# Counting edges per pair of nodes, 98 columns a matmul, in a graph network kernel

### What does this kernel compute?

```python
# 6250 nodes, 256 features, 200000 edges sorted by dst
def mean_aggregate(x, src, tgt, n):
    summed = segment_sum(x[src], tgt, n)
    count = segment_sum(ones(len(src)), tgt, n)
    return summed / maximum(count, 1.0)[:, None]

def sage(x, src, tgt, W_l, b, W_r):
    return mean_aggregate(x, src, tgt, len(x)) @ W_l + b + x @ W_r

xn = layernorm(x)
h = relu(sage(xn, src, dst, W1_l, b1, W1_r))
x = x + sage(h, src, dst, W2_l, b2, W2_r) + linear_attention_block(xn)
x = x + mixture_of_8_experts_top2(layernorm(x))
```

### Which lines change?

Destinations are counted in pairs. A tile has 64 pairs, each with its own window of 128 edges, and one matmul counts one pair: 98 columns (2 x 49) of the moving operand, into its own quarter of the group's 392 PSUM columns. The windows of pairs are found on the chip: for each tile of 128 groups a first gather brings 384 edges a group, VectorE counts how many lie ahead of each of the four pairs, and a second gather brings each pair's 128 edges. Keys are stored as halves, scaled by 1/1024. In layer 1 the one-hots are made in four blocks of 16 pairs, low and key one-hots of a block together, each block with buffers of its own.

```diff
-CHUNKS = 3
+QUADS = 4
+PN = GN // QUADS          # 2 nodes
+PC = PN * TILES           # 98 columns
+TP = GROUPS * QUADS       # 64 pairs a tile
+BLOCK = 16
+BLOCKS = TP // BLOCK      # 4
...
 # norm_phase, gpsimd: 12 gathers of 32 edges for each of 7 r, instead:
+            def find(r):
+                pool.wait_ge(n_at, 1)
+                if r >= 2:
+                    pool.wait_ge(n_pairs, r - 1)
+                pool.indirect_dma_start(group[r % 2][:].rearrange("p n c -> p (n c)"), None, flat,
+                                        bass.IndirectOffsetOnAxis(ap=group_at[:, r:r + 1], axis=1)).then_inc(n_groups[r % 2], 16)
+            def collect(r):
+                pool.wait_ge(n_pairs, r + 1)
+                for q in range(QUADS):
+                    pool.indirect_dma_start(keep["gathered"][:, r, q].rearrange("p n c -> p (n c)"), None, flat,
+                                            bass.IndirectOffsetOnAxis(ap=pair_at[:, r, q:q + 1], axis=1)).then_inc(n_gather, 16)
...
 # norm_phase, vector, at the start of each of 7 steps:
+            def starts(r):
+                dve.wait_ge(n_groups[r % 2], r // 2 * 16 + 16)
+                for q in range(QUADS):
+                    last = nc.vector.tensor_scalar(ahead[:, q, :], group[r % 2][:, :, 1], limit[:, r, q:q + 1], 0.0,
+                                                   ALU.is_lt, ALU.add, accum_out=first[:, r, q:q + 1])
...
 # layer1_phase
-    hot_key = sb("hot_key", [P, ONEHOTS, CHUNKS, GC], F16)
-    hot_lo = [sb(f"hot_lo{i}", [P, P, GROUPS * CHUNKS], F16) for i in range(2)]
+    hot_key = [sb(f"hot_key{i}", [P, BLOCK, PC], F16) for i in range(BLOCKS)]
+    hot_lo = [sb(f"hot_lo{i}", [P, P, BLOCK], F16) for i in range(BLOCKS)]
...
-    HEAD, LOOK, LOWS = 3, 7, 10
+    HEAD, LOOK = 1, 2
...
             def multiply(t, b, g):
-                pe.wait_ge(c_hot, t * GROUPS + (g + 1))
+                pe.wait_ge(c_hot, t * BLOCKS + (g * QUADS // BLOCK + 1))
                 pe.wait_ge(c_evac, t * GROUPS + (g + 1))
-                for c in range(CHUNKS):
-                    last = nc.tensor.matmul(pc[g % BANKS][:, 0:GC], hot_lo[b][:, :, g * CHUNKS + c],
-                                            hot_key[:, g % ONEHOTS, c, :], start=(c == 0), stop=(c == CHUNKS - 1))
+                for q in range(QUADS):
+                    k, i = divmod(g * QUADS + q, BLOCK)
+                    last = nc.tensor.matmul(pc[g % BANKS][:, q * PC:(q + 1) * PC], hot_lo[k][:, :, i], hot_key[k][:, i, :],
+                                            start=True, stop=True)
                 last.then_inc(c_group, 1)
...
+            def onehots(t, k, first=False):
+                if not first:
+                    dve.wait_ge(c_group, (t - 1) * GROUPS + (k + 1) * BLOCK // QUADS)
+                if k == 0:
+                    nc.vector.tensor_copy(key[:], keys[:, bass.ds(t * TP, TP)]).then_inc(c_keys, 1)
+                nc.vector.tensor_tensor(hot_lo[k][:], iota_lo[:],
+                                        lows[:, bass.ds(t * TP + k * BLOCK, BLOCK)].unsqueeze(1).to_broadcast([P, P, BLOCK]),
+                                        ALU.is_equal)
                 dve.wait_ge(c_keys, t + 1)
-            def onehots(t, g):
-                dve.wait_ge(c_group, t * GROUPS + (g + 1))
-                for c in range(CHUNKS):
-                    last = nc.vector.tensor_scalar(hot_key[:, g % ONEHOTS, c, :], iota_key[:], key[:, g, c:c + 1],
+                for i in range(BLOCK):
+                    last = nc.vector.tensor_scalar(hot_key[k][:, i, :], iota_key[:], key[:, k * BLOCK + i:k * BLOCK + i + 1],
                                                    None, ALU.is_equal)
                 last.then_inc(c_hot, 1)
...
             def step(t, b, first=False, last=False):
-                if not last:
-                    keys(t + 1)
-                for g in range(GROUPS):
-                    if g == HEAD and not first:
+                for k in range(BLOCKS):
+                    if k == HEAD and not first:
                         head(t - 1)
-                    if g == LOOK:
+                    if k == LOOK:
                         look(t, b)
-                    if g == LOWS and not last:
-
-                        lows(t + 2, b)
                     if not last:
-                        onehots(t + 1, g)
+                        onehots(t + 1, k)
                 if not first:
                     tail(t - 1)
```

More of the change, by code:

```diff
@@ L39 @@
 GROUPS = P // GN
-CHUNKS = 3
-GE = CHUNKS * P
-EROW = 32
-WROWS = GE // EROW
+GE = 3 * P
+QUADS = 4
+PN = GN // QUADS
+PC = PN * TILES
 GC = GN * TILES
+TP = GROUPS * QUADS
+BLOCK = 16
+BLOCKS = TP // BLOCK
 ROW = 400
@@ L61 @@
 LO_SCALE = 2048.0
-FAR = -1.0e6
-ONEHOTS = 4
+KS = 2.0 ** -10
+FAR = 1.0e6 * KS
 BANKS = 2
@@ L77, in program @@
         d = dict(
-            edges=dram("edges", [(N_EDGES + GE) // EROW, 2 * EROW], F32),
+            edges=dram("edges", [2 * (N_EDGES + GE) // P, P], F32),
             adj=dram("adj", [TILES, P, TILES * P // 4], I32),
@@ L120, in program @@
         with ExitStack() as graph:
-            keep["window"] = sb(graph, "window", [P, STILES, WROWS], I32)
+            keep["start"] = sb(graph, "start", [P, STILES], F32)
             run(edge_phase, t_in, keep)
[L123 to L126, removed]
+            keep["lo_all"] = sb(graph, "lo_all", [P, STILES, P, QUADS], F16)
+            keep["key_all"] = sb(graph, "key_all", [P, STILES, P, QUADS], F16)
+            keep["iota_key"] = sb(graph, "iota_key", [P, PC], F16)
+            keep["iota_lo"] = sb(graph, "iota_lo", [P, P, BLOCK], F16)
             keep["yh"] = sb(graph, "yh", [P, TILES, D + 2], F16)
@@ L135, in program @@
             with ExitStack() as windows:
-                keep["keybase"] = sb(windows, "keybase", [P, STILES * P, CHUNKS], F32)
-                keep["gathered"] = sb(windows, "gathered", [P, STILES, GE, 2], F32)
+                keep["keybase"] = sb(windows, "keybase", [P, P, QUADS], F32)
+                keep["gathered"] = sb(windows, "gathered", [P, STILES, QUADS, P, 2], F32)
                 run(norm_phase, t_in, keep)
@@ L165, in edge_phase @@
     pair = sb("pair", [EP, ELEN, 2], F32)
-    pad = sb("pad", [P, CHUNKS, 2], F32)
+    pad = sb("pad", [P, GE // P, 2], F32)
     first_i = sb("first_i", [1, ROWS], I32)
@@ L177, in edge_phase @@
     within = sb("within", [P, STILES], F32)
[L178 to L181, removed]
     spread = mem.enter_context(nc.psum_tensor("spread", [P, 512], F32))
@@ L224, in _ @@
             nc.gpsimd.memset(keep["ident"][:], 0.0).then_inc(e_const, 1)
-            nc.gpsimd.iota(steps[:], [[0, STILES], [1, WROWS]], base=0, channel_multiplier=0,
-                           allow_small_or_imprecise_dtypes=True).then_inc(e_const, 1)
             pool.wait_ge(e_const, 6)
@@ L233, in _ @@
                                         bass.IndirectOffsetOnAxis(ap=row_i[:, r:r + 1], axis=0)).then_inc(e_rows, 16)
-            pool.wait_ge(e_const, 8)
+            pool.wait_ge(e_const, 7)
             pool.wait_ge(e_rows, 16 * STILES)
@@ L277, in _ @@
             nc.vector.tensor_scalar(src_i[:], src_i[:], 7, None, ALU.logical_shift_right).then_inc(e_split, 1)
-            nc.vector.tensor_scalar(dst_i[:], dst_i[:], TILES, None, ALU.mult).then_inc(e_split, 1)
             nc.vector.tensor_copy(pair[:, :, 0], lo_i[:]).then_inc(e_split, 1)
+            dve.wait_ge(e_split, 3)
+            nc.vector.tensor_scalar(pair[:, :, 1], src_i[:], KS, None, ALU.mult).then_inc(e_split, 1)
             dve.wait_ge(e_split, 4)
-            nc.vector.tensor_tensor(pair[:, :, 1], src_i[:], dst_i[:], ALU.add).then_inc(e_split, 1)
+            nc.vector.scalar_tensor_tensor(pair[:, :, 1], dst_f[:, 0:ELEN], TILES * KS, pair[:, :, 1], ALU.mult, ALU.add)\
+              .then_inc(e_split, 1)
             dve.wait_ge(e_rows, 16 * STILES)
@@ L290, in _ @@
             dve.wait_ge(e_search, 5)
-            nc.vector.scalar_tensor_tensor(start_f[:], below[:], float(ROW), within[:], ALU.mult, ALU.add)\
+            nc.vector.scalar_tensor_tensor(keep["start"][:], below[:], float(ROW), within[:], ALU.mult, ALU.add)\
               .then_inc(e_search, 1)
             dve.wait_ge(e_search, 6)
[L294 to L304, removed]
 def norm_phase(nc, sem, mem, d, t_in, keep):
@@ L338, in norm_phase @@
     tmp = sb("tmp", [P, 2], F32)
+    group = [sb(f"group{i}", [P, GE, 2], F32) for i in range(2)]
+    group_at = sb("group_at", [P, STILES], I32)
+    limit = sb("limit", [P, STILES, QUADS], F32)
+    ahead = sb("ahead", [P, QUADS, GE], F32)
+    first = sb("first", [P, STILES, QUADS], F32)
+    pair_at = sb("pair_at", [P, STILES, QUADS], I32)
     scale = sb("scale", [P, 2], F32)
@@ L346, in norm_phase @@
     n_w, n_b = sem("n_w"), sem("n_b")
-    n_gather = sem("n_gather", pool_dma=True)
+    n_groups, n_gather = [sem(f"n_groups{i}", pool_dma=True) for i in range(2)], sem("n_gather", pool_dma=True)
```

(104 more changed lines are left out.)

### What does the profiler show before the change?

One profiled execution on the slowest core, in us unless ns is written; L12 is line 12 of the kernel. 1 busy time (PEld: TensorE's weight loads), 2 busy tenths in 40 slices (PEclk: granted clock), 3 DMA queues, 4 the chain that ended last, 5 costly groups with the idle time before them and its releaser, 6 DMA issues. The chain is left out here.

```text
span 3201.8 us, 56468 instructions
## 1 busy us (share of the span) xinstructions
PE 2775.3 (87%) x16803; PEld 2220.9 (69%) x16804; DVE 1736.5 (54%) x5215; ACT 866.4 (27%) x1733; POOL 571.9 (18%) x497
## 2 busy tenths in 40 slices
PE   2786899999999999998999998698888855999987
PEld 1454788888888888887999997355555533555554
DVE  5434988888898989871111111466666542333332
ACT  1332333333333333330000000122222122444443
POOL 3544000000000000000000000102222232555554
PEclk9898999999999999998999999699888877999999
DMA  4331111111111111112232322702211201333333
GB/s 132 104 93 31 40 59 46 58 48 57 50 55 57 49 58 46 58 48 89 94 102 97 101 98 72 246 23 59 56 58 46 77 28 28 57 54 54 56 53 45
DMA packets 168895, 214.99 MB, mean 67 GB/s; under 512 B 31558, under 2 KB 146382, under 8 KB 168344
## 3 DMA queue, kind: packets, MB, share of 16 engines
q1 hardware_dynamic: 140068, 176.12, 16.8%
q0 software_dynamic: 28784, 38.36, 6.5%
HBM read 119.81 MB, written 94.62 MB: 67 GB/s over the span
## 5 line engine op out<-in xcount | busy, mean ns | idle before, releaser
L808 PE MATMUL ph<-yh,counts 128*128 128x258 f16 x2401 | 569.4, 274 | 31.5 <-issue 30.3
L912 DVE TENSOR_SCALAR hot_key<-iota_key,key 128x392 f16<-128x392 f16 x2352 | 566.7, 320 | 50.4 <-PE pc L798 44.5
L809 PE MATMUL pl<-yl,counts 128*128 128x256 f16 x2401 | 567.4, 273 | 0.0
L861 ACT ACTIVATE counts<-pc 128x392 fp8e4<-128x392 f32 x784 | 389.8, 497 | 607.2 <-PE pc L798 602.4
L798 PE MATMUL pc<-hot_key,hot_lo 128*128 128x392 f16 x2352 | 521.2, 331 | 20.6 <-DVE hot_key L912 14.8
L1046 PE MATMUL h_ph<-y2h,whole 128*128 128x256 f16 x2401 | 525.7, 273 | 7.5 <-DMA whole<-adj 7.5
L1047 PE MATMUL h_pl<-y2l,whole 128*128 128x256 f16 x2401 | 525.6, 273 | 0.0
L808 PEld LDWEIGHTS ph<-yh,counts 128*128 128x128 fp8e4 x2401 | 349.7, 146 | 60.9 <-issue 46.8
L798 PEld LDWEIGHTS pc<-hot_key,hot_lo 128*128 128x128 f16 x2352 | 316.1, 147 | 80.8 <-DVE hot_key L912 32.9
L809 PEld LDWEIGHTS pl<-yl,counts 128*128 128x128 fp8e4 x2401 | 351.0, 146 | 14.9 <-issue 0.3
L1046 PEld LDWEIGHTS h_ph<-y2h,whole 128*128 128x128 fp8e4 x2401 | 349.4, 146 | 7.9 <-issue 7.5
(11 more groups left out here) (286 smaller groups left out, 3461.4 us busy)
## 6 DMA issues: line engine op xcount, KB each, us to landing
adj<-counts SPq DMA_DIRECT2D x49, 784.0 KB, 3.3
whole<-adj SPq DMA_DIRECT2D x49, 784.0 KB, 4.7
we<-in_ffn_W SPq DMA_DIRECT2D x16, 512.0 KB
xb<-in_x SPq DMA_DIRECT2D x7, 896.0 KB, 5.9
acc<-xr SPq DMA_DIRECT2D x7, 896.0 KB
xnt<-xnt_sb SPq DMA_DIRECT2D x14, 448.0 KB, 4.1
xt<-xnt SPq DMA_DIRECT2D x49, 128.0 KB, 2.0
acc_in<-acc SPq DMA_DIRECT2D x49, 128.0 KB, 2.0
```

Source lines behind the costliest of these rows:

```text
L808: nc.tensor.matmul(ph[:, 0:D + 2], counts[b][:, :, hi], yh[:, hi, :], start=(hi == 0), stop=(hi == TILES - 1))
L809: last = nc.tensor.matmul(pl[:, 0:D], counts[b][:, :, hi], yl[:, hi, :], start=(hi == 0), stop=(hi == TILES - 1))
L861: nc.scalar.activation(counts[b][:, g * GN:(g + 1) * GN, :].rearrange("p n h -> p (n h)"), pc[g % BANKS][:, 0:GC], ACT.Copy, scale=1.0 / C ...
L912: last = nc.vector.tensor_scalar(hot_key[:, g % ONEHOTS, c, :], iota_key[:], key[:, g, c:c + 1], None, ALU.is_equal)
```

### What were the times without the change?

| what | value |
|---|---|
| time, median of 3 runs | 3204.03 us (3202.16 to 3204.82) |
| the profiled execution: its time, its span | 3203.4 us, 3201.8 us |
| 400 to 800 us, inside layer 1: busy TensorE, VectorE, ScalarE | 386.92, 357.15, 154.52 us |
| granted TensorE clock in that stretch | 1.00 of full speed |
| 160 to 240 us, inside the normalising phase: TensorE busy, clock | 64.37 of 80 us, 0.91 |
| layer 1, one group on TensorE (3 count matmuls, 6 of the sums), start to start | 1.16 us |
| `look`, mean of one | 1787 ns |
| `tail`, its first operation to the next tile's keys | 1.6 us |

### What happened to the run time?

The kernel needs nearly the same time, 0.4% more.

The changed kernel takes 3215.57 us, median of 6 runs (3213.8 to 3220.83), beside 3204.03 us for the kernel before: ratio 1.004, 95% interval 1.0027 to 1.0052. The profiled execution has a span of 3215.2 us.

What follows compares the result with a forecast made beforehand. TensorE and VectorE both nearly fill the first layer, so order decides: a 22.9 us tile, 0.3 more than now, makes +13 over 48 tiles, plus perhaps 3 us earlier, beside a shorter first fill: 3,219 us, range 3,140 to 3,270.

Steps and rivals of the forecast that it cites:

- TensorE saves, VectorE does not: First graph layer: TensorE's group falls from 1.16 us to 0.9 to 1.1; VectorE's key one-hots cost 9.9 us against 11.1, low ones about 4.7 against 3.36.
- The order holds the tile: First graph layer: engine work is a draw, so the order decides; a tile takes 22.9 us, 0.3 more than now.
- one chain: Steps of one first-layer tile, from head to next head, summing to 22.9 us; 48 tiles make +13.
- the steps from block two to the tail: TensorE issues the projection three groups into block two, 2.9 us, then 2.4 to the end of ScalarE's copy.
- the blocks: VectorE's one-hot work in a first-layer tile comes in four blocks of about 3.7 us each.
- the look: Step of a first-layer tile between block one and block two, put at 1.8 us.
- the tail: Step of a first-layer tile after ScalarE's copy of the projection, put at 1.6 us.
- The early phases: Phases ahead of the first graph layer: two-step edge gather, with 28 VectorE counting operations, and wider turn add perhaps 3 us.
- a shorter first fill of one-hots: Early phases: a shorter first fill stands beside the perhaps 3 us added; no size given.
- The strongest way to be faster: First graph layer: short one-hots follow at about 90 ns, the cycle falls to TensorE's roughly 20 us, the time to about 3,090 us.

### Why was the prediction right, and where its sum was luck?

The prediction was 3,219 us, slower by 15; measured were 3215.57, slower by 11.5. The main cause: VectorE's one-hots did not get cheaper (744.9 us against 734.3), and in the new order VectorE waits 1.9 to 2.9 us a tile for TensorE's projection, so that TensorE's saving turns into idle time and the tile takes at full clock what it took before, 22.66 us. The idle time then lowered TensorE's granted clock in the layer from 1.00 to 0.93, and that made the kernel slower instead of equal: with the clock back at 1.00 it took 3202.79 us. The prediction had the first of these and not the second.

**TensorE saves, VectorE does not: right.** The prediction said that TensorE's shorter count matmuls save time but VectorE's one-hots cost as much as before, so that the order decides. TensorE's group fell from 1.16 to 0.92 us. But a one-hot of a quarter of the columns takes 248 ns where the long one took 320, and sixteen in a row take 2.58 us, 155 ns apart, where long ones stood 231 apart. With 64 instead of 48 of them and a third more low one-hots, VectorE works 744.9 us on one-hots against 734.3. The Trainium skill, page "VectorE: DVE Perf Modes", section "The TRN2 errata", says that a VectorE instruction that reads from SBUF pays a fixed extra latency, so that many small ones pay it many times; the 248 against 320 ns agree.

**The order holds the tile: right, and its size a little too large.** The prediction added up a tile along one chain (head, block, look, block, three groups of TensorE, projection, tail, block, head) to 22.9 us against 22.64, which gave +13 us. At full clock, with 24 unused matmuls a tile put into TensorE's idle time, the mean tile is 22.66 us, as before, so this term is worth nothing: the steps from block two to the tail take 5.66 us, not 5.3, but the blocks, the look and the tail are each 0.1 to 0.25 us shorter than forecast (all from the tile from 928.90 us). The chain itself is shown. VectorE stands still 1.9 to 2.9 us ahead of each tail, until the projection is there; before, that wait was 0.16 us. With the turn, root product and projection moved two or three groups forward the tail's wait fell to 0.16 us, the tile to 21.52 and the kernel to 3142.76 us. The same move in the kernel before brought 16 us of its 3207.13, so with an early projection the change is worth 49 us. With VectorE's tail put behind the next block instead, the time was 3172.49 us: the tail no longer waited, but the next head waited 0.8 us for TensorE's sums.

**The clock: left out of the sum, and what made the kernel slower.** TensorE now waits up to 2.0 us at the head of a block, and the granted clock in the layer fell from 1.00 to 0.93; stretches follow such waits in which a group takes 1.60 us instead of 0.92 and sums matmuls follow 0.21 us apart instead of 0.11: the lower of the clock's two levels, 1.2 against 2.4 GHz. With the 24 unused matmuls a tile the clock was 1.00, the mean tile 22.66 us instead of 23.05 and the kernel 12.8 us faster, at 3202.79. The Trainium skill, page "TensorE: Matmul & The Clock Gate", section "The HAM clock gate", says that the clock follows how busy the array has lately been; the rise from 0.93 to 1.00 with nothing but more work agrees. The slow stretch costs time only where nothing absorbs it: 22 tiles in which it came ahead of a TensorE wait took 22.5 to 22.9 us, as at full clock, and 19 in which it came behind took 23.1 to 23.8.

**The early phases: wrong sign.** The prediction added perhaps 3 us for the two-step gather and the wider turn, beside a shorter first fill of one-hots. The loop does end about 2.4 us later and the turn takes 2.6 us longer, but the first head comes 6.8 us sooner: 4.1 us are the shorter fill, and 7.7 us come from the time between the loop's end and the turn phase, 10.8 us before and 3.1 now. The prediction had no term for that gap. GpSimd wrote its tables (17.3 us for the keys) at the end of the phase before, but by the trace they end only 0.8 us behind the loop; what filled the rest stays open.

**The sum, and luck.** In the profiled executions the first head comes 6.8 us sooner, the layer from first head to last takes 18.3 us longer, and what follows 1.9 longer: 13.4 us, the difference of their spans (the medians differ by 11.5). The forecast had +13 for the chain, which is about 0 at full clock; nothing for the clock, which is 47 tiles times 0.38, some 18 us; and a small plus for the early phases, which is a minus of 6.8. That the change brings no gain rests on a mechanism that the runs bear out. That it came out slower, and so near to 3,219, is luck: with the clock at 1.00, as the run with the unused matmuls had it, the time was 3202.79 us, no slower than the kernel before.

**The strongest way to be faster,** one-hots 90 ns apart and 3,090 us, falls with the measured 155 ns.

### What carries over to other kernels?

Splitting an operand into narrower pieces helps the engine that streams columns, and does nothing for one that pays mostly per instruction: price a short instruction from two rows of different width before counting on the split. When work is regrouped into larger blocks, follow one turn of the loop through all engines, and put work that another engine waits for, like the projection here, ahead of the block that would delay it. Where another engine holds the chain, work saved on TensorE becomes idle time, and that can cost a second time through its clock, as it did here with some 18 us. A mean clock does not price this: look where the slow stretch falls, and whether a wait behind it takes it up.

### What did the runs show of the hardware that was not expected?

Adding 24 matmuls a tile to the changed kernel, about 2.6 us of TensorE's time at the sums' 0.11 us each, made it 12.8 us faster, since the granted clock rose from 0.93 to 1.00.

The count matmuls of 98 columns follow each other at about 65 ns: the group of 0.92 us less six sums matmuls at 0.11, over four. At 392 columns they stood about 167 ns apart (the group of 1.16 us, three of them), so a quarter of the columns took 0.39 of the time.

The clock's fall does not come with every wait: the tile from 928.90 us ran at 1.00 although TensorE waited 1.57 and 2.00 us in it ahead of count matmuls, as in tiles whose clock fell. What tells them apart stays open.
